# A landing wait at every twelfth gather of the first round

## The diff under test

Ahead of every twelfth gather of the first round (but not ahead of the first), POOL waits until the group's slot semaphore, or that of the group before, has counted the gathers issued so far. The second round calls the same function with this turned off.

```diff
+STRETCH = 12
...
+            def stretch_landed(g, j):
+                k, use, rows = (g % NS, g // NS, j) if j else ((g - 1) % NS, (g - 1) // NS, TPG)
+                pool.wait_ge(r_land[k], use * (16 * TPG) + 16 * rows)
+
-            def gather_group(g, table, lists, ring):
+            def gather_group(g, table, lists, ring, rests):
                 for j in range(TPG):
+                    if rests and (g or j) and (g * TPG + j) % STRETCH == 0:
+                        stretch_landed(g, j)
                     pool.indirect_dma_start(ring[g % len(ring)][:, j * D:(j + 1) * D], None, table[:, :],
...
-                gather_group(g, xw_rows, srci, slots)
+                gather_group(g, xw_rows, srci, slots, True)
...
-                gather_group(g, ht_rows, reli, slots)
+                gather_group(g, ht_rows, reli, slots, False)
```

## The computation

```python
xw = x @ W
ew = edge_attr @ edge_w
msg = xw[src] * ew
out = jax.ops.segment_sum(msg, dst, num_segments=x.shape[0])
out = out + b
```

## Baseline

| what | us |
|---|---|
| kernel, median of 3 runs (5253.11 to 5256.43) | 5254.79 |
| profiled execution, its own time | 5256.23 |
| profiled execution, span | 5254.4 |
| PE busy in matmuls | 3507.7 |
| POOL busy | 2557.0 |
| DVE busy | 2353.9 |
| first gather of the first round starts | 82.5 |
| last gather of the first round starts | 1095.5 |

### Profiler output for the unedited kernel

The page is one execution under the profiler, slowest core; times in us unless marked ns, Lnnn a source line. Parts: engine busy times, 40 slices in busy tenths (PEclk is TensorE's granted clock), DMA queues, the critical chain, the costliest instruction groups (busy, mean ns, idle before and its releaser), DMA issues. The chain is left out here.

```text
span 5254.4 us, 67756 instructions
## 1 busy us (share of the span) xinstructions
PE 3507.7 (67%) x22480; PEld 2291.5 (44%) x22480; DVE 2353.9 (45%) x5073; ACT 1079.8 (21%) x2251; POOL 2557.0 (49%) x2510
## 2 busy tenths in 40 slices
PE   3877877776766666743333333357655999999997
PEld 3544444443544444432222222246642555555554
DVE  6555555544555555543444444448872131121303
ACT  1222222243111111122111111126651010010101
POOL 3777777724777777715777777743310000000001
PEclk8999999988888888865555555569987999999998
DMA  3333333334232232213444444446635767757674
GB/s 90 101 103 103 103 102 106 103 133 148 95 94 94 91 94 94 91 55 110 127 126 126 126 126 129 127 152 205 208 120 201 299 240 297 305 222 304 223 305 157
DMA packets 480910, 792.65 MB, mean 151 GB/s; under 512 B 108539, under 2 KB 281639, under 8 KB 480644
## 3 DMA queue, kind: packets, MB, share of 16 engines
q1 hardware_dynamic: 355888, 513.52, 27.7%
q0 software_dynamic: 90496, 189.62, 12.8%
q10 hardware_dynamic: 34260, 86.15, 4.2%
HBM read 597.40 MB, written 191.66 MB: 150 GB/s over the span
## 5 line engine op out<-in xcount | busy, mean ns | idle before, releaser
L1370 PE MATMUL psS<-big,xsb 128*128 128x448 f16 x2744 | 971.6, 354 | 31.1 <-DMA big<-A_rows 22.6
L1370 PE MATMUL psA<-big,xsb 128*128 128x448 f16 x2744 | 971.5, 354 | 0.0
L713 POOL DMA_INDIRECT big<-axt_rows,srci x784 | 818.7, 1044 | 267.9 <-issue 238.2
L684 POOL DMA_INDIRECT big<-xw_rows,srci x784 | 762.0, 972 | 323.0 <-issue 238.3
L684 POOL DMA_INDIRECT big<-ht_rows,reli x784 | 776.3, 990 | 266.7 <-issue 234.4
L1142 PE MATMUL ps<-xsb 128*128 128x416 bf16 x3920 | 766.8, 353 | 0.0
L1116 PE MATMUL psS<-big 128*128 128x128 f32 x3136 | 508.5, 330 | 337.9 <-DMA big<-ht_rows,reli 335.0
L1116 PEld LDWEIGHTS psS<-big 128*128 128x128 f32 x3136 | 477.9, 241 | 414.9 <-DMA big<-ht_rows,reli 376.0
L823 ACT CAST xsb<-ps 128x416 f16<-128x416 f32 x784 | 396.0, 505 | 1193.4 <-PE ps L1142 1193.4
L1142 PEld LDWEIGHTS ps<-xsb 128*128 128x128 bf16 x3920 | 401.2, 102 | 311.4 <-issue 49.3
L1266 PE MATMUL ps<-identh,xsb 128*128 128x128 bf16 x784 | 101.3, 310 | 615.2 <-DVE xsb L1789 615.2
(11 more groups left out here) (254 smaller groups left out, 4175.2 us busy)
## 6 DMA issues: line engine op xcount, KB each, us to landing
big<-A_rows SPq DMA_DIRECT2D x112, 2744.0 KB, 15.4
A_rows<-xsb ACTq DMA_DIRECT2D x196, 416.0 KB, 2.7
xg_rows<-big SPq DMA_DIRECT2D x98, 512.0 KB, 3.9
big<-xg_rows SPq DMA_DIRECT2D x98, 512.0 KB, 3.3
ht_rows<-big SPq DMA_DIRECT2D x49, 512.0 KB, 2.6
big<-srcq_list SPq DMA_DIRECT2D x98, 256.0 KB, 3.9
big<-xw_rows,srci POOLq DMA_INDIRECT x784
big<-ht_rows,reli POOLq DMA_INDIRECT x784
```

What stands on the lines that cost most here:

```text
L684: pool.indirect_dma_start(ring[g % len(ring)][:, j * D:(j + 1) * D], None, table[:, :], bass.IndirectOffsetOnAxis(ap=lists[:, g * TPG + j: ...
L713: pool.indirect_dma_start(wide[g % NS][:, j, :], None, axt_rows[:, :], bass.IndirectOffsetOnAxis(ap=srci[:, g * TPG + j:g * TPG + j + 1], ...
L1370: m = pe.matmul(sums, xs[:, t, k, :], Aring[:, r, :, t, :], start=(t == 0), stop=(t == NB - 1))
```

## A guess before measuring

The prediction took POOL's issuing of gathers to bound the first round. It added 64 pauses of 1.45 us each, 93 us, all on the path, and forecast 5348 us, with 5325 to 5375 as the range.

## Timing with the edit

Slower: a run takes 2.6% more time than it did.

The kernel takes 5390.39 us (median of 8 runs, 5380.22 to 5400.19) where before takes 5256.67 us (5253.11 to 5260.35, 8 runs of the same sessions): 133.7 us more, ratio 1.0256 with a 95% interval of 1.0244 to 1.0267. The span of the profiled execution is 5388.3 us against 5254.4.

A forecast was written before the change was run, and what follows sets the result against it.

The forecast's parts named there:

- POOL has no lead, so whatever it loses delays the end of the round: First round: POOL's gather issue waits only for "issue", so any pause delays the multiplication, window sums and round's end.
- The wait ahead of gather 12 is free: First round's first new wait: said to cost nothing, since POOL stands 13.7 us ahead of gather 16 anyway.
- A pause is about 1.75 us, 1.45 more than before: At each new first-round wait, POOL's 0.30 us gap between gathers was to become about 1.75 us, until the landing.
- The sum is 64 pauses and nothing else: First round: 64 x 1.45 = 93 us added, all on the path; later rounds only start later.
- The upper bound, 64 x 1.8 = 115 us: First round: the most the 64 counted pauses were to add; the lower bound was 64 x 1.1 = 70 us.
- The drained queue may make the slow gathers near the start short: Rival, first round: shorter slow gathers win at most 22 us, giving about 5235 us; chance of faster 0.03.

## Afterwards

### Why the prediction was wrong

The kernel became slower by 133.7 us (5256.67 to 5390.39), 2.6%; 5348 us was forecast, with 5325 to 5375 as the range. The direction was right, the sum too small.

The main cause: POOL, the engine that issues the gathers, does so without any slack in the first round, and at each of the 65 new waits it stands until the last gather's data have landed. 64 of these pauses delay the round, in all by 110.8 us more than the 0.30 us gaps that they replace; they also shift the gathers against the work of DVE, the vector engine, and the gathers became 21.2 us longer in sum. Two runs show it. With the same 65 waits put on gathers that had already landed the kernel took 5270.48 us against 5268.65 for the kernel before (ratio 0.9999): met waits are free, and the cost comes with the standing. With one of the two waits taken away at the group heads the pause there shrank from 2.28 to 1.83 us, the gather behind it grew from 1.39 to 1.90 us, the round took 1150.5 us against 1146.2, and the kernel still lost 127 us.

Step by step:

- "POOL has no lead, so whatever it loses delays the end of the round": right. The gathers of the round took 133.2 us more and the span 133.9; what follows takes the same time to within 4 us.
- "The wait ahead of gather 12 is free": right. It became a pause of 1.71 us, and POOL then still stood 13.6 us ahead of gather 16, which began at 131.9 us where before it began at 132.6.
- "A pause is about 1.75 us, 1.45 more than before": this is one term that was mis-sized. Its own parts, 1.51 us to DVE's start less 0.1 plus 0.27, give 1.68 and not 1.75, and the 4.7 us of DVE's idling beside them is 4.64 in the row; neither matters much. For the 32 pauses in the middle of a group 1.75 holds (1.78 us). The 32 at a group head are 2.28 us. The same landing lets DVE start at 727.04 and POOL only at 727.77, because the gather there carries two waits (the older one is for the multiplication of two groups before); with one wait left it started 0.23 us after DVE. The mean pause is 2.03 us, and 64 x 1.73 = 111 us instead of 93.
- "The sum is 64 pauses and nothing else": this term was missing. A gather that starts while DVE compares two operands in SBUF (1.22 us, once a group), with 0.13 us or more of it left, ends 0.81 us after that instruction, wherever in it the gather began. Before the change the gathers and DVE kept step, 8 gathers to a group of 10.0 us, and nearly all missed it, as one gather began just ahead of the comparison and the next near its end. A pause at a group head moves the second gather behind it into the comparison: 1.39 instead of 0.94 us, 32 times. With those of a few other places this made 21.2 us. The upper bound, 64 x 1.8 = 115 us, covers the pauses (110.8 us) and leaves nothing for this.
- "The drained queue may make the slow gathers near the start short": it did not. The gathers of 6.3 to 6.4 us are still there, and no gather became shorter than 0.94 us.

The Trainium skill, DMA: Bandwidth & Descriptors, "Anatomy of one DMA", puts most of a DMA's fixed time into the write receipt ahead of the semaphore's update. The trace shows a delay behind the issue (a gather is 0.94 us on POOL and its data release DVE 1.5 us after that), and no run here shows the receipt by itself.

What stays open: with the mid-group waits alone (33 of 65) the kernel took 5345.13 us against 5268.65, with pauses of 1.83 to 3.86 us in the places that had 1.71 to 1.98 with all waits. Cutting the edge-attribute loads to an eighth (the messages are then wrong) took the mean pause from 2.68 to 2.31 us and left 12 of the 32 at 2.6 us or more, with no gain that the time shows (5341.3 us against 5275.02 before). So a landing's length changes with what else is under way, and these runs don't settle with what; that it is DMA traffic is likely and not shown.

### What to carry to other kernels

Before you add a wait to the engine that sets the pace, ask where it has slack. In this back-to-back stream of issues each wait on the newest transfer cost the whole way from the end of its issue to its landing (1.4 us and more beyond the usual gap, 64 times), while the same wait on a transfer of at least four issues earlier was free. And when a pause is put into a stream that runs in step with another engine, look at what its next instructions will meet: shortening the pause by 0.45 us gave nothing here, as the gather behind it ended 0.81 us after DVE's comparison in either case.

### What the runs showed of the hardware

- A gather (an indirect DMA of 128 rows, 0.94 us on POOL) that starts while DVE's comparison of two SBUF operands runs (128x1024 float32, 1.22 us), with 0.13 us or more of it left, ends 0.81 to 0.83 us after that instruction: 1.39 us for one begun 0.64 us into it, 1.89 us for one begun 0.15 us into it. One that starts just ahead of the instruction isn't lengthened (0.94 us), nor is one that starts during DVE's multiplication with an operand in PSUM (0.94 us).
- A second semaphore wait on a gather costs 0.45 us when POOL really stands (2.28 against 1.83 us), and nothing when both are met (0.30 us gap).
- The landing of the same mid-group gathers, seen from POOL's pause, was 1.71 to 1.98 us in the full change and 1.83 to 3.86 us in the kernel without the pauses at group heads.
